# Two-layer graph network on one core: layer 0's edge products in row halves, node stages reordered

## The diff under test

In `edges0` the embedding of lanes 0, 1 and of lanes 2, 3 lies on 16 partitions; a block-diagonal `fc1` gives the hidden values of lanes 0, 1 on partitions 0 to 63 and of lanes 2, 3 on 64 to 127 in one product. `fc2` lies on both halves. The second bias is copied into the bank by ScalarE ahead of the products, which add to it; it was a 65th row of ones. `iota` is read from a bank, the copy of the indices is issued two groups ahead, and ScalarE's products run one step earlier.

In `node0` the zeros of `agg0` come by a DMA of ScalarE's queue, in place of a GpSimd memset. In `between` the gate is spread over the tiles, the rings are deeper, the second normalisation's roots are taken in two parts, the residual moves from GpSimd to VectorE, and layer 1's edge weights are zeroed and loaded there, in place of `edges1`. The `iota`, `step_lag` and buffer declarations are left out below.

```diff
 def edges0(k):
-        fc1, b1 = sb("fc1", [EH, HID]), sb("b1", [HID, 1])
-        fc2 = sb("fc2", [HID + 1, WN0])
+        fc1, b1 = sb("fc1", [EH, 2 * HID]), sb("b1", [2 * HID, 1])
+        fc2, b2 = sb("fc2", [2 * HID, WN0]), sb("b2", [P, WN0])
...
                     if par % H == 0:
-                        for q in range(par, par + H):
-                            k.wait(pool, s_gather[q], left(i, q, R, LANES))
-                        pool.tensor_copy(src[:, par:par + H, :], src_all[:, bass.ds(g, H), :]).then_inc(s_src, 1)
-                        k.wait(pool, s_src, ...)
+                        k.wait(pool, s_src, ...)
                     for lane in range(LANES):
                         pool.indirect_dma_start(...)
+                        if par % H == H - 2 and lane == LANES - 1:
+                            n = (par + 2) % R
+                            for q in range(n, n + H):
+                                k.wait(pool, s_gather[q], left(i + (par + 2 - n), q, R, LANES))
+                            pool.tensor_copy(src[:, n:n + H, :], src_all[:, bass.ds(g + 2, H), :]).then_inc(s_src, 1)
...
                     wait(pe, s_hidS, i + par)
-                    for q in range(2):
-                        r = slice(32 * q, 32 * q + NB0)
-                        ins = pe.matmul(hid_ps[:, q, :], fc1[r, :], embed[r, par, :], start=True, stop=True)
-                    ins.then_inc(s_hid, 1)
+                    pe.matmul(hid_ps, fc1[:, :], embed[:, par, :], start=True, stop=True).then_inc(s_hid, 1)
...
-                    wait(pe, s_vec, (i + (par - 1)) * NV)
-                    for lane in range(LANES):
-                        ins = pe.matmul(w_ps[par % 2][:, lane, 0:WN0], hid[:, par % 2, lane * P:(lane + 1) * P], fc2[:, :],
-                                        start=True, stop=True)
+                    pe.wait_ge(s_bias, i + (par + 1))
+                    for l in range(2):
+                        for q in range(2):
+                            half = slice(q * HID, (q + 1) * HID)
+                            ins = pe.matmul(w_ps[par % 2][:, 2 * q + l, 0:WN0], hid[half, par % 2, l * P:(l + 1) * P], fc2[half, :],
+                                            start=False, stop=True, skip_group_check=True)
...
+                def bias(i, par):
+                    wait(act, s_vec, (i + (par - 1)) * NV)
+                    act.copy(w_ps[par % 2][:, :, 0:WN0],
+                             bc(b2[:, :].rearrange("p (a n) -> p a n", a=1), [P, LANES, WN0])).then_inc(s_bias, 1)
...
                     for par in range(n):
-                        j, q = back(i, par, 2, U)
+                        if live(i, par, STEPS):
+                            silu(i, par)
+                        j, q = back(i, par, 1, U)
                         if live(j, q, STEPS):
                             times_y0(j, q, groups[par])
-                        j, q = back(i, par, 3, U)
+                        j, q = back(i, par, 2, U)
                         if live(j, q, STEPS):
                             far_lanes(j, q)
                         if live(i, par, STEPS):
-                            silu(i, par)
+                            bias(i, par)
 def node0(k):
-                pool.memset(k.agg0[:, :, :], 0.0).then_inc(s_zero, 1)
-                pool.wait_ge(s_zero, 3)
+                pool.memset(zero[:, :, :], 0.0).then_inc(s_zero, 1)
...
+                    if w == 3:
+                        act.wait_ge(s_zero, 3)
+                        act.dma_start(k.agg0[:, :, :], bc(zero[:, :, :], [P, W + 1, AGG0])).then_inc(s_cleared, 16)
...
+                act.wait_ge(s_cleared, 16)
 def between(k):
-                for c in range(NCH):
-                    pool.wait_ge(s_feat, (c + 1) * C)
-                    pool.tensor_tensor(k.resid[:, run(c), :], k.resid[:, run(c), :], agg[:, run(c), 0:D], ALU.add).then_inc(s_add, 1)
+                e.zero(pool)
...
+                e.load(sp)
...
                 for w in range(W):
                     add(w)
-                    if w % C == 3 and w > C:
-                        gate(w // C - 1)
-                gate(NCH - 1)
-                link.settle()
-                dve.tensor_scalar(var[:, :], flat(mv[:, :, 1:2]), EPS, None, ALU.add).then_inc(s_std_in, 1)
+                    if c >= 0 and q == 2:
+                        gate_s(c)
+                    if c >= 0 and q == 3:
+                        gate_v(c)
+                    if c >= 0 and q == 4:
+                        lift_v(c)
+                    if c >= 0 and q == 5:
+                        row_stats(range(c * C, c * C + 4))
+                    if c >= 0 and q == 6:
+                        row_stats(range(c * C + 4, (c + 1) * C))
+                    if c > 0 and q == 0:
+                        row_means(c - 1)
+                    if w == W - 7:
+                        row_variance(0)
+                    if w == W - 3:
+                        row_scale(0)
 def edges1(k):
-                sp.wait_ge(s_zero, 7)
-                for t, w in weight_loads():
-                    sp.dma_start(t, w).then_inc(s_weights, 16)
...
-                for t, w in radial_loads():
-                    act.dma_start(t, w).then_inc(s_radial, 16)
```

More of the change, by code:

```diff
@@ L212, in edges0 @@
         msg = sb("msg", [P, 2, LANES, AGG0])
-        names = ["weights", "ones", "hid", "hidS", "wps", "vec", "agg", "acc", "x0", "far", "src_all", "src", "rows", "ends"]
-        (s_weights, s_ones, s_hid, s_hidS, s_wps, s_vec, s_agg, s_acc, s_x0, s_far, s_src_all, s_src,
+        names = ["weights", "fc1", "cleared", "bias", "iota", "hid", "hidS", "wps", "vec", "agg", "acc", "x0", "far", "src_all", "src", "rows", "ends"]
+        (s_weights, s_fc1, s_cleared, s_bias, s_iota, s_hid, s_hidS, s_wps, s_vec, s_agg, s_acc, s_x0, s_far, s_src_all, s_src,
          s_rows, s_ends) = [k.sem("e0_" + n) for n in names]
@@ L334, in step @@
                         sums(j, q)
-                pe.wait_ge(s_weights, 80)
-                pe.wait_ge(s_ones, 1)
+                pe.wait_ge(s_weights, 112)
+                for q in range(2):
+                    for lane in range(LANES):
+                        ins = pe.matmul(w_ps[q][:, lane, 0:WN0], k.ident[:, :], fc2[:, :], start=(lane % 2 == 0), stop=True,
+                                        skip_group_check=True)
+                ins.then_inc(s_cleared, 1)
                 sweep(pe, STEPS, step, 3, unroll=U)
@@ L341, in _ @@
             def _(act):
-                act.wait_ge(s_weights, 80)
+                act.wait_ge(s_weights, 112)
+                act.wait_ge(s_cleared, 1)
                 def silu(i, par):
@@ L376, in steps @@
                         if live(i, par, STEPS):
-                            silu(i, par)
-                steps(0, (0, 0) + loaded(act, k.step_group, 0, U - 2, 0, GROUPS - 1, COUNTED))
+                            bias(i, par)
+                steps(0, loaded(act, k.step_lag, 0, U, 0, GROUPS - 1, COUNTED))
                 with act.Fori(U, STEPS - U + 1, U) as i:
-                    steps(i, loaded(act, k.step_group, i - 2, U, 0, GROUPS - 1, COUNTED))
-                steps(STEPS, loaded(act, k.step_group, STEPS - 2, 2, 0, GROUPS - 1, COUNTED), 3)
+                    steps(i, loaded(act, k.step_lag, i, U, 0, GROUPS - 1, COUNTED))
+                steps(STEPS, loaded(act, k.step_lag, STEPS, 2, 0, GROUPS - 1, COUNTED), 2)
             @block.vector
             def _(dve):
+                dve.tensor_copy(iota_ps, k.iota[:, :]).then_inc(s_iota, 1)
+                dve.wait_ge(s_iota, 1)
                 def messages(i, par, g):
@@ L462, in last, with __init__, zero, load @@
         self.at(self.n)
+class EdgeWeights:
+    U, HC, PART = 8, 48, 24
+    ORDER = (2, 0, 1)
+    N_WEIGHTS, N_RADIAL = 16 * 29, 16 * 16
+    def __init__(self, k):
+        sb = lambda name, shape: k.sb("e1_" + name, shape)
+        self.a = k.a
+        self.w_rbf = sb("w_rbf", [P, 2, WN1])
+        self.ws_val, self.ws_val_t, self.wg = sb("ws_val", [96, S0]), sb("ws_val_t", [S0, 96]), sb("wg", [S0, V0])
+        self.adot = sb("adot", [P, HEADS * AS])
+        self.w1a, self.w1b, self.w1c = sb("w1a", [96, 164]), sb("w1b", [P, P]), sb("w1c", [P, 96])
+        n = HEADS * self.PART
+        self.w2a, self.w2b, self.w2c = sb("w2a", [96, n]), sb("w2b", [P, n]), sb("w2c", [P, n])
+        self.c2a, self.c2b, self.c2c = sb("c2a", [96, 1]), sb("c2b", [P, 1]), sb("c2c", [P, 1])
+        self.rbf_y0 = sb("rbf_y0", [P, self.U, P])
+        self.s_zero, self.s_weights, self.s_radial = k.sem("e1_zero"), k.sem("e1_weights"), k.sem("e1_radial")
+    def zero(self, pool):
+        for t in (self.w1b, self.w1c, self.w2a, self.w2b, self.w2c):
+            pool.memset(t[:, :], 0.0).then_inc(self.s_zero, 1)
+        pool.memset(self.w_rbf[:, :, :], 0.0).then_inc(self.s_zero, 1)
+        pool.memset(self.rbf_y0[:, :, :], 1.0).then_inc(self.s_zero, 1)
+    def load(self, sp):
+        sp.wait_ge(self.s_zero, 7)
+        n = 0
```

(156 more changed lines are left out.)

125 lines of the change are left out of this document (68 added, 57 removed).

## The computation

```python
h = relu(layernorm(x));  x = x + L0(h);  h = relu(layernorm(x));  x = x + L1(h)

def L0(h):                       # s, v: scalar and vector parts of h; sh, embed: per edge
    xs, xv = s @ W1_s / 8, v @ W1_v / sqrt(32)
    w = silu(embed @ fc_w1 + fc_b1) @ fc_w2 + fc_b2          # (E,8) -> (E,64) -> (E,192)
    w_ss, w_sv, w_vs, w_vv = split(w, [64, 64, 32, 32])
    xs_e, xv_e = xs[src], xv[src]
    msg = [w_ss * xs_e * sh0, w_vv * dot(xv_e, sh1) / sqrt(3),
           w_sv * xs_e * sh1, w_vs * xv_e * sh0]             # 384 numbers per edge
    agg = segment_sum(msg, dst) / 4
    out_s, out_v = agg_s @ W2_s + s @ Wsc_s, agg_v @ W2_v + v @ Wsc_v
    return h + [silu(out_s[:64]), out_v * silu(out_s[64:])]
```

## Baseline

| what | us |
|---|---|
| median of 3 runs | 4312.07 (4311.2 to 4313.31) |
| profiled execution, own time | 4305.01 |
| its span | 4303.2 |

### Its profile

One profiled execution on the slowest core, in us unless ns is written; L12 is line 12 of the kernel. 1 busy time (PEld: TensorE's weight loads), 2 busy tenths in 40 slices (PEclk: granted clock), 3 DMA queues, 4 the chain that ended last, 5 costly groups with the idle time before them and its releaser, 6 DMA issues. The chain is left out here.

```text
span 4303.2 us, 115593 instructions
## 1 busy us (share of the span) xinstructions
PE 3940.5 (92%) x25974; PEld 3174.0 (74%) x25975; DVE 3634.9 (84%) x9448; ACT 3070.0 (71%) x10156; POOL 2796.8 (65%) x2787
## 2 busy tenths in 40 slices
PE   7899999999998749999999999999999999929899
PEld 3566666666667438888888888888888888828885
DVE  7688888888885839999999999999999999967773
ACT  3577777777774428888888888888888888836661
POOL 1777777777770147777777777777777777616650
PEclk9899999999999769999999999999999999969995
DMA  3333333232331134343333343333333333327761
GB/s 112 82 71 71 71 72 70 69 69 69 69 69 47 43 78 109 107 109 108 107 107 106 106 110 108 106 106 107 107 108 108 105 107 107 99 89 223 215 184 38
DMA packets 489097, 424.53 MB, mean 99 GB/s; under 512 B 260243, under 2 KB 394558, under 8 KB 488894
## 3 DMA queue, kind: packets, MB, share of 16 engines
q0 software_dynamic: 119808, 204.63, 18.8%
q1 hardware_dynamic: 367934, 218.88, 18.1%
q10 hardware_dynamic: 1280, 0.15, 0.0%
HBM read 330.90 MB, written 92.43 MB: 98 GB/s over the span
## 5 line engine op out<-in xcount | busy, mean ns | idle before, releaser
L275 POOL DMA_INDIRECT e_rows<-table,e_src x832 | 857.0, 1030 | 298.9 <-issue 206.4
L636 POOL DMA_INDIRECT e_msg<-table_src,e_ends x832 | 850.0, 1022 | 286.5 <-issue 265.9
L646 POOL DMA_INDIRECT e_far<-table_dst,e_ends x832 | 824.8, 991 | 253.5 <-issue 245.9
L679 PE MATMUL psum<-ident,e_q 128*128 128x128 f32 (+1 forms) x4992 | 704.5, 278 | 114.0 <-ACT e_t L796 88.5
L796 ACT COPY e_t<-psum 128x512 f32<-128x512 f32 (+1 forms) x1248 | 688.6, 588 | 147.6 <-PE psum L679 147.0
L679 PEld LDWEIGHTS psum<-ident,e_q 128*128 128x128 f32 (+1 forms) x4992 | 552.7, 139 | 280.1 <-ACT e_t L796 238.4
L322 PE MATMUL psum<-e_msg,e_sel 128*128 128x384 f32 x2048 | 705.3, 487 | 1.5 <-DVE agg L428 1.5
L322 PEld LDWEIGHTS psum<-e_msg,e_sel 128*128 128x128 f32 x2048 | 382.3, 190 | 208.5 <-DVE e_msg L420 2.7
L312 PE MATMUL psum<-e_fc,e_hid 65*128 65x192 f32 x2048 | 405.3, 341 | 0.0
L312 PEld LDWEIGHTS psum<-e_fc,e_hid 65*128 65x128 f32 x2048 | 329.3, 191 | 99.5 <-issue 99.2
L356 ACT ACTIVATE e_x<-e_rows,e_sh 128x160 f32 x1024 | 351.8, 417 | 59.7 <-DVE e_msg L415 59.5
(11 more groups left out here) (240 smaller groups left out, 9383.7 us busy)
## 6 DMA issues: line engine op xcount, KB each, us to landing
values<-e_outv SPq DMA_DIRECT2D x208, 320.0 KB
s_value<-values SPq DMA_DIRECT2D x208, 320.0 KB, 3.3
e_rows<-table,e_src POOLq DMA_INDIRECT x832
e_rbf<-in_ea_q SPq DMA_DIRECT2D x208, 64.0 KB
e_msg<-table_src,e_ends POOLq DMA_INDIRECT x832
e_far<-table_dst,e_ends POOLq DMA_INDIRECT x832
e_embed<-in_ea_h SPq DMA_DIRECT2D x256, 40.0 KB
e_y<-in_ea_g SPq DMA_DIRECT2D x208, 36.0 KB
```

What stands on the lines that cost most here:

```text
L275: pool.indirect_dma_start(out=rows[:, par, lane, :], out_offset=None, in_=k.table0[:, :], in_offset=bass.IndirectOffsetOnAxis(ap=src[:, pa ...
L636: pool.indirect_dma_start(out=msg[:, par, lane, :], out_offset=None, in_=k.table_src[:, :], in_offset=bass.IndirectOffsetOnAxis(ap=ends[:, ...
L646: pool.indirect_dma_start(out=far[:, slot, lane, :], out_offset=None, in_=k.table_dst[:, :], in_offset=bass.IndirectOffsetOnAxis(ap=ends[: ...
L679: ins = pe.transpose(turn_ps[bank][0:m, lane * P:(lane + 1) * P], src[:, lane, lo:lo + m], k.ident[:, :])
```

## Forecast, written ahead of the run

TensorE was taken to bound layer 0's edge steps before the change, with GpSimd's gathers a 4.2 us floor. Savings of 102 + 17 + 9 + 17 - 2 = 143 us gave 4,169 us, between 4,115 and 4,232 us.

## On the chip

New time over old: 0.9645, so faster.

The kernel after takes 4160.62 us (median of 4 runs, 4158.4 to 4162.75); the kernel before took 4312.69 us beside it. The ratio is 0.9645, with a 95% interval of 0.9628 to 0.9662: 152 us less, where 143 us were forecast.

A forecast was written before the change was run, and what follows sets the result against it.

The forecast's parts named there:

- The period will be 4.25 us, 102 us saved: Layer 0's edge stage: each of 256 steps falls from about 4.65 to 4.25 us, 0.40 us less, 102 us saved.
- TensorE alone would reach about 3.9 us; the halves and the joined hidden product save 0.6 to 0.9 us: Layer 0's edge steps: if the halves overlap, TensorE's work falls 0.6 to 0.9 us per step, a period near 3.9 us.
- GpSimd's gathers are a floor at 4.2 us that the change leaves alone: Layer 0's edge steps: gathers (794.2 us) and issue (191.1 us) in 1,090 us hold the period at 4.2 us or more.
- ScalarE about 4.0 us, VectorE near 3.9 us per step: Layer 0's edge steps: ScalarE gains a 0.8 us bias copy, loses a third of its silu; VectorE's ten operations stay.
- It ends slower, at a period of 4.9 us, if the halves do not overlap and ScalarE's list is drained serially: Layer 0's edge stage: adds 64 us against some 41 us gained elsewhere, 4,335 us; slower given 0.04.
- Spreading the gate over the tiles saves 17 us, taking most roots of the second normalisation early 9 us: Between the layers: six gate stalls of about 2.8 us and an 18.7 us normalisation stall shrink, saving 17 and about 9 us.
- The later tiles: no net change: Between the layers: later tiles gain a deeper ring but VectorE takes the residual, so no net change.
- Layer 1's weights loaded early save 17 us: Layer 1's start: its first edge load moves from 1551.4 to about 1534.7 us, all on the path, 17 us.
- Zeros by DMA cost 2 us, because they gate the end of the first node stage: First node stage: zeros written by DMA gate its end, so 2 us are subtracted from the saving.

## Looking back

### Why the prediction was right, and where its steps were not

**Main cause.** The kernel went from 4312.69 to 4160.62 us, and layer 0's edge stage gave most of it: 1207.9 to 1101.1 us, 106.8 of the 146.6 us between the profiled executions, because its 256 steps went from 4.65 to 4.25 us. Two things had to fall together. The edge-weight products now lie on the two 64-row halves of the array, and the halves run at the same time: 0.85 us per step, against 1.40 before, and 1.50 when all were put on one half, where the whole gain was gone (4323.69 us). And GpSimd's copy of the indices moved ahead of its use; with that copy alone put back, the stage took 1131.1 us. So 76.8 us came with TensorE's shorter step and the last 30.0 us needed the copy. What `iota` in a bank and ScalarE's products one step earlier contributed was not tried alone.

The Trainium skill, page "TensorEngine Tiling (Array Packing)", Key Properties, says that different tiles of the array can load weights and multiply in parallel. The trace agrees: 1.50 us on one half, 0.85 us on two.

Point by point:

- *The period will be 4.25 us, 102 us saved*: right, 4.25 us and 106.8 us. In part this was luck, since both limits it was set from were misjudged (the next two points).
- *TensorE alone would reach about 3.9 us; the halves and the joined hidden product save 0.6 to 0.9 us*: wrong. TensorE itself stands at 4.25 us: with a quarter of the gathers left out it waited for nothing and the stage did not move (1099.9 us). The halves saved 0.55 us, but the joined hidden product saved nothing (0.58 to 0.62 us), as its two parts had run at the same time before, and the scatter products took 2.78 in place of 2.67 us. The net is 0.40 us. The scatter's first product is the longer one, also with all edge weights on one half; why was not tried.
- *GpSimd's gathers are a floor at 4.2 us that the change leaves alone*: the floor exists, and it hid any further relief of TensorE (a quarter of the scatter left out gave 6 us). But the change did not leave it alone: with the index copy in its old place the stage averages 4.37 us per step (1131.1 against 1101.1 us at 4.25). The estimate came out at 4.2 because it counted the gathers and their issue and left out 38.3 us in which GpSimd waited for that copy, and the change then removed this wait.
- *ScalarE about 4.0 us, VectorE near 3.9 us per step*: right. With a lane cut from both TensorE and GpSimd they were 98% busy at a period of 3.92 us. ScalarE's new copy of the biases took 0.80 us, as estimated.
- *It ends slower, at a period of 4.9 us, if the halves do not overlap and ScalarE's list is drained serially*: with all on one half the period was indeed 4.90 us (4323.69 us), but TensorE alone made it, waiting for nothing.
- *Spreading the gate over the tiles saves 17 us, taking most roots of the second normalisation early 9 us*: 24.0 and 10.1 us. The gate was under-sized. TensorE's stalls were 16.4 us before and 2.2 after, much as counted. What was left out is the clock: before, behind each gate's stall of 2.5 to 2.8 us, the granted clock fell to the lower level (0.50 of full speed, 1.2 GHz) for some 3 us, and after the change it stayed at full speed. The first half between the layers, before and after (length, busy of TensorE, weight loads, VectorE, ScalarE, GpSimd, granted clock):

```profile
1331.40:1422.10 90.70, 74.08 (x440) 70.85 (x441) 42.21 (x150) 27.37 (x55) 0.00 (x0) 0.91 0.18 54
```

```profile
1231.30:1298.00 66.70, 64.47 (x441) 62.78 (x441) 41.29 (x143) 30.57 (x62) 1.99 (x7) 1.00 0.28 78
```

  The same products keep TensorE busy for 74.08 us at a mean granted clock of 0.91 and for 64.47 us at 1.00.

- *The later tiles: no net change*: the two profiled executions differ by +8.0 us, and the granted clock goes with it. Before, TensorE ran at the lower level (0.50 of full speed, 1.2 GHz) in three stretches of this half, some 28 us together; after, for the first 51 us and some 3 us later on. Ahead of these 51 us TensorE had been idle for 8.81 us, and after 6 us of products it was idle for 4.07 us more, behind a square root on ScalarE that waited for VectorE. At the lower level a tile takes 2.30 us, at full clock down to 1.27 us. This half in the kernel before, then in the kernel before with only the edge stage changed, which has the same code here:

```profile
1441.30:1526.30 85.00, 76.93 (x294) 42.54 (x294) 72.34 (x334) 34.39 (x136) 12.73 (x5) 0.83 0.28 82
```

```profile
1336.00:1425.80 89.80, 83.48 (x293) 46.00 (x294) 73.12 (x334) 34.35 (x136) 12.84 (x5) 0.75 0.25 77
```

  The kernel after, then the one with a quarter of the gathers left out, again with the same code here:

```profile
1307.10:1400.10 93.00, 85.43 (x293) 47.25 (x294) 76.58 (x365) 34.17 (x137) 0.00 (x0) 0.71 0.24 75
```

```profile
1310.70:1398.30 87.60, 81.10 (x294) 44.98 (x294) 75.76 (x365) 34.19 (x137) 0.00 (x0) 0.75 0.25 79
```

  At the same mean granted clock, 0.75, the half took 89.8 us with the old code and 87.6 with the new. So the new code is not slower there, and the 8.0 us go with the clock, which varied between executions: in seven other profiled runs the new code took 87.6 us at 0.75 to 99.4 us at 0.63. What set the clock so differently behind the same idle times stays open, and what the residual on VectorE costs by itself was not tried.

- *Layer 1's weights loaded early save 17 us*: 19.3 us, as reasoned; the first edge load now follows the last table store by 5.3 us.
- *Zeros by DMA cost 2 us, because they gate the end of the first node stage*: the size is close by accident, and the reason was wrong. The DMA had landed by 59.8 us, long before the stage's last product at 109.7 us. Two large terms were missed. The memset had held one small VectorE instruction for 15.90 us in place of 0.32, so the start gained 15.7 us. The DMA of 9.6 MB then stretched the small weight loads beside it, the table stores started late, and the first node stage lost 18.9 us; the longer set-up of the edge stage cost 3.5 us. With the memset back and the DMA gone the stage's last product came at 102.1 in place of 109.7 us. It had come at 106.5 us in the kernel before, so the stage's other edits, a deeper ring of banks for the products among them, gave some 4 us; they were not tried alone.

The Trainium skill, page "SBUF — State Buffer", Who interferes with whom, says that a VectorE instruction such as a tensor_scalar can, in the modes that use two ports, need the same port pair as GpSimd, and that the second to issue blocks until the first is done. The trace shows such a block: the memset started at 4.32 us, the shift at 4.63 us, and both ended at 20.4 to 20.5 us.

Sum of what was forecast, 143 us; of the account, 146.6 us; measured over runs, 152 us. The total was near because the largest term was right, in part by luck, and because the misses (+18.9, +8.0, +3.5 against -15.7 and -7 on the gate) nearly cancelled.

### What to carry to other kernels

When a stage has two engines within a few per cent of the same period, cutting either shows next to nothing (here at most 6 us, and 87 us for both): cut both in one run before calling either free. Count an engine's waits on its own short helpers as part of its floor: behind a copy of 0.24 us GpSimd stood idle for 0.79 us, where 0.30 us is usual between two gathers. Products of depth 64 are worth laying on different halves of the array, here 0.85 us per step in place of 1.50; their order in the list did not matter, and both halves writing to one bank was not tried. A transfer that is "off the path" can still stretch small loads of another queue that gate the path. Before a difference between two profiled stretches is put down to the code, compare their granted clocks.

### What the runs showed that was not expected

- Eight half-array instructions, four products, took 0.85 us whether the halves alternated or came in two blocks of four, and 1.50 us on one half.
- Joining two products of 8 rows into one of 16 rows and twice the output width gave nothing: 0.58 and 0.62 us from start to start. The two small ones, at rows 0 and 32, had run at the same time already: two of their instructions took 0.43 us, as long as one.
- The stage's scatter begins with a longer instruction behind products of 64 rows (0.59 us) than behind products of 65 rows (0.49 us).
- The same code in the second half between the layers took 87.6 to 99.4 us in different profiled runs, at mean granted clocks of 0.75 to 0.63.
- A GpSimd memset of 16.10 us made a VectorE shift of 0.32 us last 15.90 us.
- A DMA of 9.6 MB, 39.0 us long, stretched seven issues of another queue from 3.77 to 11.87 us; without it they took 3.77 us again.
